# Twenty identity transposes ahead of TensorE's first work in a gated cross-attention and quantised feed-forward block

## The chip, the cores and the metric

The kernel runs on one core of a Trainium2 chip. The metric is the device time of one launch in microseconds, as the median of several runs. Engine names follow the profile: PE is TensorE (matmuls), PEld its weight loads, DVE is VectorE, ACT is ScalarE, POOL is GpSimd, SP is SyncE, which here only issues DMAs.

## The reference, cut to what matters

The input x has 32 batches of 224 rows of 512; each batch has a context of 750 rows of 384. The block is a cross-attention with 16 heads of width 32, then a feed-forward part with quantised activations and weights. Both results are scaled by the tanh of a gate and added to x.

```python
q  = layernorm(x) @ Wq.T ;  k, v = split(ctx @ Wkv.T)
a  = softmax(where(mask_of_query_row, q * 32**-0.5 @ k.T, -1e9))
x1 = x + tanh(g_xattn) * (a @ v)
h  = gelu(bitlinear(layernorm(x1), w1, b1))
y  = x1 + tanh(g_ffn) * bitlinear(h, w2, b2)
```

A masked query row has equal weights over all 750 context rows, so its result is the mean of v. The masked rows stand at the end of a batch. For this input the mask touches only the last quarter (56 rows) of a batch's queries; the kernel tests this on the chip and has a slow path for batches where it isn't so.

## The kernel before

**Phase A** (to about 1377 us) does the attention, one period for each of the 32 batches. In period b PE computes the scores, the transposed probabilities and the weighted sums of batch b, and between these the keys and values of batch b + 1, so that it always has a matmul to issue. The products with the context are split in high and low parts, three matmuls each, to keep the precision of 32 bits. **Phase B** does the feed-forward part in 56 steps of 128 rows.

Every engine has its own instruction stream, written out by hand in the order in which it is to run; they meet only at semaphores. The order on PE is set by the helpers `even`, `odd` and `period` (from L1081) and by `batches` (L230), which runs a first period with b = -1 (only the projection of batch 0), then a hardware loop of eight turns of two periods, `middle`, a second such loop of seven turns, and two periods written out.

What comes ahead of PE's first work, and in its first period:

- SP issues the loads of the first context `y` (L309), of the value half and the key half of `wkv` (L310, L311), of `wq` (L317) and of small things. ACT's queue loads the first pair of x quarters into `xa` (L548, L549).
- POOL builds the identity `ident` (L447 to L449). PE's stream begins with a wait for it (`a_const` at 3, L1003).
- ACT rounds the first `y` to its high part in three pieces (L554; each raises `a_yh`), then the two halves of `wkv` (L558), copies `wq` (L560), takes the tanh of the gates (L562), and copies the transposed x out of PSUM bank 4 (`turned`, L567).
- DVE takes the moments of `xa` (L742, L744), the low parts of `y` (L817), normalises `xa` (L750, L752) and takes the low parts of `wkv` (L823), value half first.
- PE's period -1 is `odd(-1, ...)` with attends off: `turn` (L1005 to L1010) transposes the normalised `xa` into PSUM bank 4; `v_chunk` (L1041 to L1048) is nine matmuls of 512 columns, which wait for the value half of `wkv_l`; `k_half` (L1030 to L1038) is nine matmuls of 374 or 376 columns. The first `k_half` goes to bank 4 too, so it waits for ACT's copy L567 by `pe.wait_ge(last.xe, t + 2 + ONE)`. Then `v_chunk` and `k_half` alternate to the end of the period, with `query` (from L1012) in between.
- SP waits for `turn` before it loads the next pair of x quarters (L331, L314, L315); DVE uses that pair in the moments L742 of the first real period.

PSUM bank 7 holds `ps_rows`, the rows of the attention's result. It is first written by `turn_out` (L1070 to L1073) in period 0.

The semaphores named in `primed` start at 1, the kernel's constant `ONE`; `CC` is 3, so `a_yh` reaches `CC + ONE` = 4 when the three pieces of the first `y` are rounded.

Of the kernel before, what the change touches and what calls it, by code (L numbers as in the profile page):

```python
# [23 lines left out]
def gated_cross_attention_bit_ffn(nc, x, ctx_t, mask_row, mask_col, g_xattn, g_ffn,  # L24
# [7 lines left out]
    DC, CC, FC = D // 128, C // 128, F // 128  # L32
# [27 lines left out]
    with outer:  # L60
        def sem(name):
            return outer.enter_context(nc.semaphore(name))
# [12 lines left out]
        psum = outer.enter_context(nc.psum_tensor("psum", [128, 8, BANK], F32))  # L75
# [5 lines left out]
        ident = sb("ident", [128, 128])  # L81
# [73 lines left out]
        ps_den = psum[0:RM, 6, NG * RP:NG * RP + 2 * NP]  # L155
        ps_w = psum[:, 6, 0:2]
        ps_rows = psum[0:RM, 7, :]

        k_bank = [{(0, 0): 1, (0, 1): 1, (1, 0): 1, (1, 1): 0, (2, 0): 1, (2, 1): 1, (3, 0): 0, (3, 1): 1},
                  {(0, 0): 0, (0, 1): 0, (1, 0): 0, (1, 1): 1, (2, 0): 0, (2, 1): 1, (3, 0): 0, (3, 1): 1}]  # L160
# [8 lines left out]
        a_yh, a_yl, a_yfree = sem("a_yh"), sem("a_yl"), sem("a_yfree")  # L169
# [31 lines left out]
        ONE = 1  # L201
# [25 lines left out]
        def loop(eng, start, end):  # L227
            return nc.Fori(start, end, engines=[eng.engine], hint_back_edge=True)

        def batches(eng, period, middle, first=0):  # L230
            period(-1, 1, -1, False)
            for b in range(2 * first):
                period(b, b, 0, False)
            with loop(eng, first, B // 4) as t:
                for j in range(2):
                    period(eng.snap(2 * t + j), j, t, False)
            middle()
            with loop(eng, B // 4, B // 2 - 1) as t:
                for j in range(2):
                    period(eng.snap(2 * t + j), j, t, True)  # L240
            for j in range(2):
                period(B - 2 + j, j, B // 2 - 1, True)
# [62 lines left out]
        with nc.Block() as block:  # L305
# [696 lines left out]
            def _(pe):  # L1002
# [248 lines left out]
                def middle():  # L1251
                    pe.wait_ge(a_wsum, 1 + ONE)
                    pe.matmul(ps_w, ones[:], w_sum[:], start=True, stop=True).then_inc(a_wmm, 1)
                    pe.wait_ge(a_wmean, 1 + ONE)

                batches(pe, period, middle)

                def slow(b, n):
# [358 lines left out]
```

## Time and profile before

| | |
|---|---|
| median of three runs | 1873.32 us |
| the three runs | 1877.92, 1873.32, 1869.05 us |
| the profiled execution | 1872.22 us |
| its span, first to last instruction | 1870.4 us |
| PE busy in the span | 1807.6 us (97%) |
| mean granted clock of TensorE | 0.988 |

The span leaves out 1.8 us of the execution around the instructions. The profile gives start times from the beginning of the span. In a merged row of the timeline the second number is the time from the first start to the last end. Matmuls overlap in their pipeline, so their own durations are longer than the distance of their starts; where the speed of a stream matters, the starts are to be compared. [...]

### The profile page before, as it was taken

The numbers are of one execution on the slowest core, as the hardware profiler recorded it, in microseconds if no ns is written. First come the engines' busy times: TensorE is split into PE (matmuls) and PEld (weight loads), VectorE is DVE, ScalarE is ACT, GpSimd is POOL, SyncE is SP. The second block draws the span as 40 slices with busy tenths as digits, with TensorE's granted clock in tenths as the row PEclk, the third lists the DMA queues.
The fourth block names the chain that finished last, engine by engine and source line by source line (L and its number), as shares of the span: only waits on it lengthen the run. The fifth ranks groups of instructions, "written<-read, shape, count | busy, mean of one in ns | idle before, by whom it ended". The sixth has DMA issues, their size and how long they took to land. (4 is left out here: it accounts for less than half of the span.)

```text
span 1870.4 us, 46291 instructions
## 1 busy us (share of the span) xinstructions
PE 1807.6 (97%) x16938; PEld 1396.5 (75%) x16995; DVE 1155.2 (62%) x2015; ACT 990.6 (53%) x1639; POOL 791.2 (42%) x1091
## 2 busy tenths in 40 slices
PE   6999999999999999999999999999958999999998
PEld 6888888888888888888888888888834555555554
DVE  3555655555555655555555555555448888888885
ACT  3444444444444443444444444444327888888886
POOL 1134454443344453665556565655444222222222
PEclk9999999999999999999999999999979999999999
DMA  4132222322332222322332222322242222222221
GB/s 157 35 96 85 73 78 73 92 73 80 117 89 78 73 78 75 94 73 78 110 93 83 73 78 73 92 73 78 66 132 66 80 85 81 76 82 84 81 75 45
DMA packets 83697, 154.24 MB, mean 82 GB/s; under 512 B 9726, under 2 KB 24062, under 8 KB 83510
## 3 DMA queue, kind: packets, MB, share of 16 engines
q1 hardware_dynamic: 83310, 153.24, 27.2%
q8 instruction: 33, 0.54, 0.1%
q10 hardware_dynamic: 328, 0.25, 0.1%
q14 instruction: 26, 0.21, 0.0%
HBM read 112.99 MB, written 40.81 MB: 82 GB/s over the span
## 5 line engine op out<-in xcount | busy, mean ns | idle before, releaser
L593 ACT ACTIVATE prob<-psum,nmax 114x750 f32<-114x750 f32 x256 | 225.5, 885 | 268.0 <-DVE nmax L766 268.0
L771 DVE TENSOR_TENSOR k_l<-psum,k_h 128x376 fp32r<-128x376 f32 (+1 forms) x256 | 139.8, 546 | 286.7 <-ACT k_h L584 286.7
L766 DVE TENSOR_REDUCE nmax<-psum 114x1 f32<-114x750 f32 x256 | 228.5, 934 | 80.2 <-PE psum L1025 79.4
L1036 PE MATMUL psum<-y_h,wkv_h 128*128 128x376 f32 (+1 forms) x768 | 276.7, 360 | 1.1 <-DVE q_l L759 1.1
L584 ACT ACTIVATE k_h<-psum 128x376 fp32r<-128x376 f32 (+1 forms) x256 | 123.9, 484 | 280.7 <-PE psum L1036 280.0
L1036 PE MATMUL psum<-y_l,wkv_h 128*128 128x376 f32 (+1 forms) x768 | 255.6, 333 | 0.0
L1036 PE MATMUL psum<-y_h,wkv_l 128*128 128x376 f32 (+1 forms) x768 | 255.4, 333 | 0.0
L1046 PE MATMUL psum<-wkv_h,y_h 128*125 128x512 f32 x576 | 237.8, 413 | 0.7 <-DVE wkv_l L823 0.7
L264 POOL TENSOR_TENSOR f_x<-f_c,f_x 112x512 f32<-112x512 f32 x64 | 76.3, 1193 | 361.0 <-DMA f_c<-vmean_rows 337.6
L1046 PE MATMUL psum<-wkv_l,y_h 128*125 128x512 f32 x576 | 228.8, 397 | 0.0
L1046 PE MATMUL psum<-wkv_h,y_l 128*125 128x512 f32 x576 | 228.0, 396 | 0.0
L1556 PE MATMUL psum<-w_q,xq_t 128*128 128x512 bf16 x894 | 207.3, 386 | 9.5 <-DVE xq_t L1527 9.3
L1056 PEld LDWEIGHTS psum<-ident,prob 114*125 114x125 f32 x1536 | 187.2, 190 | 12.0 <-ACT prob L593 3.3
L1583 PE MATMUL psum<-w_q,hq_t 128*128 128x512 bf16 x842 | 191.1, 379 | 5.1 <-ACT yo L1477 2.2
L1056 PE MATMUL psum<-ident,prob 114*125 114x114 f32 x1536 | 190.2, 274 | 4.8 <-ACT prob L593 4.8
L780 DVE COPY prob_t<-psum 125x342 f32<-125x342 f32 x256 | 128.4, 512 | 104.3 <-PE psum L1056 93.5
L1556 PEld LDWEIGHTS psum<-w_q,xq_t 128*128 128x128 bf16 x896 | 85.0, 99 | 126.4 <-issue 22.3
L1455 ACT ACTIVATE hid<-hid,gelu_in 128x1024 f32<-128x1024 f32 x112 | 128.0, 1144 | 83.8 <-DVE hid L1498 83.5
L459 POOL TENSOR_TENSOR y_l<-y,y_h 128x750 fp32r<-128x750 f32 x93 | 151.0, 1650 | 26.4 <-ACT y_h L579 26.4
L1423 POOL TENSOR_SCALAR cols<-cols 128x1 f32<-128x1 f32 x56 | 10.7, 191 | 346.8 <-ACT junk L1468 346.8
L1583 PEld LDWEIGHTS psum<-w_q,hq_t 128*128 128x128 bf16 x896 | 85.2, 98 | 95.4 <-ACT yo L1477 2.8
L1036 PEld LDWEIGHTS psum<-y_h,wkv_h 128*128 128x128 f32 x768 | 144.6, 188 | 14.6 <-DVE q_l L759 1.5
(120 smaller groups left out, 3372.7 us busy)
## 6 DMA issues: line engine op xcount, KB each, us to landing
y<-in_ctx_t SPq DMA_DIRECT2D x32, 1125.0 KB, 5.7
w_part<-in_w_t SPq DMA_DIRECT2D x32, 512.0 KB, 7.1
x_rows<-f_x SPq DMA_DIRECT2D x64, 224.4 KB, 2.7
x<-x_rows SPq DMA_DIRECT2D x56, 256.5 KB, 2.7
f_x<-in_x SPq DMA_DIRECT2D x64, 224.0 KB, 5.4
out_rows<-yo SPq DMA_DIRECT2D x56, 256.0 KB, 2.1
xq_rows<-f_q SPq DMA_DIRECT2D x64, 112.0 KB, 2.6
xq<-xq_rows SPq DMA_DIRECT2D x56, 128.0 KB, 2.2
```

The costliest lines, as they stand in the source:

```text
L459: pool.tensor_tensor(y_l[:, slot, c, :], y[:, c, :], y_h[:, slot, c, :].bitcast(F32), ALU.subtract).then_inc(a_yl, 1)
L584: act.activation(k_h[:, g, s0:s1], ps_proj[k_bank[par][g, hf]][:, 0:s1 - s0], ACT.Copy).then_inc(a_kh, 1)
L593: act.activation(prob[:, e, :], ps_score[e][0:RP], ACT.Exp, bias=nmax[:, i:i + 1], accum_out=den[:, i:i + 1]).then_inc(p.exp, 1)
L766: dve.tensor_reduce(nmax[:, i:i + 1], ps_score[e][0:RP], AX.X, ALU.max, negate=True).then_inc(p.max, 1)
L771: dve.tensor_tensor(k_l[:, g, s0:s1], ps_proj[k_bank[par][g, hf]][:, 0:s1 - s0], k_h[:, g, s0:s1].bitcast(F32), ALU.subtract).then_inc(a_k ...
L780: dve.tensor_copy(prob_t[:, g % 2, e, MH:MJ, :].rearrange("p j n -> p (j n)"), ps_pt[e][1]).then_inc(p.pd, 1)
L1036: mm = pe.matmul(out_, ws[:, c, w], ys[:, slot, c, s0:s1], start=(c == 0 and n == 0), stop=(c == CC - 1 and n == 2))
L1046: mm = pe.matmul(out_, ys[:, slot, c, mcols], ws[:, c, D:], start=(c == 0 and n == 0), stop=(c == CC - 1 and n == 2))
L1056: mm = pe.transpose(ps_pt[e][hf][:, RP * j:RP * j + RP], prob[:, e, MC * jj:MC * jj + MC], ident[0:RP, 0:RP])
L1455: act.activation(seg, seg, ACT.Gelu, scale=gelu_in[:, 0:1]).then_inc(t_g, 1)
L1556: mm = pe.matmul(ps_h[i][:, BANK * o:BANK * o + BANK], xq_t[:, j % 2, 128 * c:128 * c + 128], w1_q[:, c, at_:at_ + BANK], start=(c == 0), ...
L1583: mm = pe.matmul(ps_y, hq_t[:, (j - LAG) % 2, 128 * c:128 * c + 128], w2_q[:, c, :], start=(c == 0), stop=(c == FC - 1))
```

## The change

PE gets one wait and twenty instructions ahead of its first period. The wait is for the third piece of the first rounded `y` (L554). Each of the twenty transposes takes the 128 by 128 identity in 32-bit floats as its input and also as the matrix that is streamed, and writes to the first 128 columns of PSUM bank 7. No semaphore is raised by them and no instruction reads what they write. Nothing else in the kernel is changed.

```diff
--- before.py
+++ after.py
@@ -155,6 +155,7 @@
         ps_den = psum[0:RM, 6, NG * RP:NG * RP + 2 * NP]
         ps_w = psum[:, 6, 0:2]
         ps_rows = psum[0:RM, 7, :]
+        ps_warm = psum[:, 7, 0:128]
 
         k_bank = [{(0, 0): 1, (0, 1): 1, (1, 0): 1, (1, 1): 0, (2, 0): 1, (2, 1): 1, (3, 0): 0, (3, 1): 1},
                   {(0, 0): 0, (0, 1): 0, (1, 0): 0, (1, 1): 1, (2, 0): 0, (2, 1): 1, (3, 0): 0, (3, 1): 1}]
@@ -1253,6 +1254,9 @@
                     pe.matmul(ps_w, ones[:], w_sum[:], start=True, stop=True).then_inc(a_wmm, 1)
                     pe.wait_ge(a_wmean, 1 + ONE)
 
+                pe.wait_ge(a_yh, CC + ONE)
+                for i in range(20):
+                    pe.transpose(ps_warm, ident[:], ident[:])
                 batches(pe, period, middle)
 
                 def slow(b, n):
```

## Rows read from the trace of the kernel before

**Rows 1.** The page: span, busy time of PE, its granted clock in 40 slices.

```profile
span 1870.4 us, 46291 instructions
...
PE 1807.6 (97%) x16938; PEld 1396.5 (75%) x16995; DVE 1155.2 (62%) x2015; ACT 990.6 (53%) x1639; POOL 791.2 (42%) x1091
...
PEclk9999999999999999999999999999979999999999
```

**Rows 2.** Timeline, all engines, 0 to 24 us: start us, us, what, [idle before, releaser].

```profile
6.71 2.26 ACT L554 ACTIVATE y_h<-y 128x750 fp32r<-128x750 f32 x3 [1.75 <-DMA y<-in_ctx_t]
...
12.45 0.55 DVE L752 TENSOR_SCALAR xa<-xa,x_mv,x_keep 114x512 f32<-114x512 f32 x1
12.91 3.42 DVE L823 TENSOR_TENSOR wkv_l<-w_q,wkv_h 128x1536 fp32r<-128x1536 f32 x2
...
13.10 0.99 PE L1009 MATMUL psum<-ident,xa 114*128 114x114 f32 x4 [13.10 <-DVE xa L752]
...
14.81 0.76 PE L1046 MATMUL psum<-wkv_h,y_h 128*125 128x512 f32 x1 [0.72 <-DVE wkv_l L823]
...
15.03 1.92 ACT L560 ACTIVATE wq_s<-w_q 128x2048 f32<-128x2048 f32 x1 [1.43 <-DMA w_q<-in_wq_t]
...
15.80 0.63 PE L1046 MATMUL psum<-wkv_h,y_l 128*125 128x512 f32 x1
...
16.22 0.63 PE L1046 MATMUL psum<-wkv_h,y_h 128*125 128x512 f32 x1
...
16.94 0.53 ACT L567 ACTIVATE xn_t<-psum 128x456 f32<-128x456 f32 x1
...
18.31 0.39 PE L1046 MATMUL psum<-wkv_h,y_l 128*125 128x512 f32 x1
...
18.54 0.33 PE L1036 MATMUL psum<-y_h,wkv_h 128*128 128x376 f32 x1
...
20.08 0.40 PE L1046 MATMUL psum<-wkv_h,y_h 128*125 128x512 f32 x1
...
22.19 0.34 PE L1036 MATMUL psum<-y_h,wkv_h 128*128 128x374 f32 x1
```

**Rows 3.** Busy time by stretch: length, PE, PEld, DVE, ACT, POOL, PEclk, DMA share, GB/s.

```profile
14.80:18.20 3.40, 3.39 (x8) 2.71 (x9) 1.53 (x1) 2.44 (x3) 0.00 (x0) 1.00 0.81 274
18.60:22.00 3.40, 3.40 (x19) 3.01 (x18) 1.17 (x3) 1.08 (x2) 0.39 (x1) 1.00 0.34 102
```

**Rows 4.** All executions of `turn` (L1009): duration in ns, min/median/max.

```profile
L1009 PE MATMUL psum<-ident,xa x64: 261/261/422, 13.1 to 1262.8; 114*128 114x114 f32 x64
```

**Rows 5.** Timeline: the next use of the x quarters.

```profile
47.36 0.69 DVE L742 BATCH_NORM_STATS2 x_stats<-xa 114x6 f32<-114x512 f32 x1
```

**Rows 6.** Timeline of PE in the last period of phase A.

```profile
1358.75 2.87 PE L1056 MATMUL psum<-ident,prob 114*125 114x114 f32 x12 [0.71 <-ACT prob L593]
1361.41 0.42 PE L1073 MATMUL psum<-ident,o_t 128*57 128x128 f32 x1
...
1366.54 1.78 PE L1056 MATMUL psum<-ident,prob 114*125 114x114 f32 x12 [0.71 <-ACT prob L593]
```

**Rows 7.** Busy time by stretch around the last period, columns as in rows 3.

```profile
1352.90:1356.20 3.30, 2.60 (x15) 2.18 (x16) 0.79 (x2) 0.46 (x1) 1.17 (x1) 0.50 0.76 220
...
1359.60:1363.00 3.40, 2.92 (x15) 2.47 (x16) 1.81 (x4) 0.91 (x2) 2.83 (x5) 0.50 0.00 0
1363.00:1366.50 3.50, 2.83 (x60) 2.08 (x56) 1.91 (x3) 0.99 (x3) 2.64 (x5) 0.50 0.00 0
1366.50:1370.00 3.50, 2.87 (x23) 2.46 (x25) 2.16 (x4) 1.66 (x4) 0.32 (x1) 1.00 0.00 0
```

**Rows 8.** Timeline of PE on leaving the second loop of phase A.

```profile
1307.22 0.27 PE L1025 MATMUL psum<-k_h,q_h 64*114 64x238 f32 x1 [1.58 <-issue]
```

**Rows 9.** Who PE waited for, the longest: us in total, times, longest us.

```profile
PE psum L1575 <- DMA xq<-xq_rows: 15.7, 1, 15.7
...
PE psum L1025 <- issue: 1.6, 1, 1.6
```

## The prediction

> **What bounds the kernel now.** The page comes first [rows 1]: PE is busy for 1807.6 of 1870.4 us, and its clock is low only near slice 30. A change worth anything must shorten PE's own stream, or the 3% in which it stands still. The largest such stall after the start is 15.7 us between the two phases [rows 9], which begins whenever phase A ends, so it moves with PE.
>
> Then the start, the only place that the change touches. In the timeline [rows 2] PE has nothing until 13.10 us. The first real matmuls of `v_chunk` start at 14.81 (the value half of `wkv_l`). Compare the starts: 15.80 and 16.22 are 0.42 us apart for 512 columns, and nine such matmuls run from 14.81 to 18.54, 3.73 us. The next nine of the same shape run from 20.08 to 22.19, 2.11 us. [...] So PE starts at the lower of its two levels and rises near 18.3, where the duration drops from 0.63 to 0.39 us. The granted clock reads 1.00 in both stretches [rows 3], though one holds 8 matmuls and the other 19 in the same 3.4 us: ahead of the first recorded change that column isn't to be believed, and I go by the spacing. The change is aimed at this low stretch.
>
> **The change part by part.**
>
> *The wait.* The third piece of `y` is rounded at 6.71 + 2.26 = 8.97 us [rows 2]. Behind the wait on PE stands only `turn`, which can't start before DVE's L752 releases it near 13.07. Cost 0.
>
> *Twenty transposes.* The nearest rows are the four of `turn`, 114 columns instead of 128, at the lower level: 0.99 us in all [rows 2], the longest single one 0.422 us [rows 4]. Their starts are thus (0.99 - 0.42) / 3 = 0.19 us apart, or 0.21 us for 128 columns. Nineteen steps and a last duration: 19 x 0.21 + 0.42 = 4.4 us, from about 9.0 to 13.4. If none overlapped the one before, 20 x 0.422 = 8.4 us, to 17.4. If they ran at the upper level from the start, half of 4.4, and they would be done by 11.3. I take 4.4, because `turn` has the same kind of operands and nearly their size.
>
> *`turn` moved behind them.* It would start at 13.4 instead of 13.10 and end at 14.4 instead of 14.09. Two things wait for it. ACT's copy L567 runs only at 16.94, behind the copy of `wq` that begins at 15.03 and lasts 1.92 us [rows 2]: 2.5 us of cover. SP's two loads of the next x quarters go out 0.3 us later; DVE reads them at 47.36 [rows 5]. And `v_chunk` starts at 14.81 for DVE's sake, 0.4 us after the new end of `turn`. Cost 0. The cover of 0.4 us is gone if a transpose takes over 0.21 + 0.4 / 20 = 0.23 us.
>
> *PSUM bank 7* is written by nothing else before period 0, after 45 us. No engine is made to wait. Cost 0.
>
> *The clock.* This is the only possible gain. From below it is 0: the transposes don't raise the level, and it rises near 18.3 as before. From above, all nine matmuls at 2.11 us instead of 3.73, a gain of 1.6. Not all of that arrives. The first `k_half` needs PSUM bank 4, from which ACT copies the transposed x, and that copy ends at 16.94 + 0.53 = 17.47, for it stands behind the load of `wq`. `v_chunk` would be done at 14.81 + 2.11 = 16.92, then PE waits for the copy and starts `k_half` at 17.5 instead of 18.54. So the most that arrives is 1.0 us, unless ACT moves too, and nothing here moves it. What comes after is relative to PE: each later stop in period -1 is a copy of a PSUM bank that PE has just filled.
>
> Do transposes raise the level? The last period of phase A is the best place to look. PE is then at 0.50 from 1352.9 to 1366.5, although it is busy 2.60 of 3.30 us at the beginning of this and 2.92 of 3.40 us later [rows 7]. The busiest stretch, 1359.6 to 1363.0, is mostly 32-bit transposes: those of L1056 run from 1358.75 to 1361.62, the one of L1073 to 1361.83 [rows 6]. The level does not rise after it. It rises after 1363.0 to 1366.5, which is less busy (2.83 of 3.50) and has none. Against this, the next stretch has 1.78 us of L1056 [rows 6] at 1.00 and the level does not fall. So transposes are at least enough to keep the upper level, and a stretch of mostly transposes was not enough to reach it. A pure run of 4.4 us is in no row. I take 0.
>
> [...]
>
> **Sum:** 0. The profiled execution was 1872.22 us, 1.1 below the median of three, 1873.32. Nothing is added to either, so the forecast is 1873.3 us. A measurement of this kernel can tell about 0.5% (9.4 us) from no change; its three runs lie 8.9 us apart.
>
> **The rivals.**
>
> *The transposes do raise the level.* For it: they fill PE for 4.4 us without a break, which no stretch of rows 7 does at the lower level, and the level was kept through the 1.78 us from 1366.5. Against it: 1359.6 to 1363.0. Result: -1.0 us, 1872.3. If the level rises in the middle of `v_chunk`, part of that.
>
> *They overrun the cover* (slower). The place is `turn`, and with it `v_chunk` at 14.81; it decides from 0.23 us a transpose. At 0.422 us each, they end at 17.4, `turn` at 18.4, and `v_chunk` starts 3.6 us late: 1876.9, or less by 1.6 if the level had risen meanwhile. For it: weights and streamed matrix are both full 128 by 128. Against it: `turn` loads weights of 128 columns too, and is at 0.19.
>
> *The later instruction stream on PE is displaced.* On leaving the second loop PE stands still for 1.58 us with no releaser but issue [rows 8], a stop that has to do with where the stream jumps, not with data. Forty more instructions (twenty weight loads, twenty matmuls) move everything behind them. Now no turn of a loop shows such a stop on PE: it is there once in the whole trace [rows 9]. Should each of the 13 jumps back in the two loops get one, that is 13 x 1.58 = 20.5 us: 1893.8. Nothing in the profile points to it, beyond the stop being there at all; should the one stop vanish, 1.6 us are gained.
>
> **How the numbers follow.** No effect 0.54; the level raised 0.36; the overrun 0.07; displaced stream 0.03. The first three together lie between -1.6 and +3.6 us, less than the 8.9 us by which equal runs differ, so the range is made of the spread: from the lowest run, 1869.05, less 1.0 for the first rival, to the highest, 1877.92, plus 1.1, about a third of the overrun: 1868 to 1879. Only the displaced stream, or a median off by more than any run shown, leaves the 0.5%: slower 0.03 + 0.01 = 0.04, faster 0.01, within 0.95.
>
> **What the profile after would show.** Twenty matmuls named psum<-ident,ident between about 9.0 and 13.4; a `turn` near 13.4; `v_chunk` at 14.8. If the forecast is right, its nine matmuls still take more than 3 us and the first `k_half` starts near 18.5. If the first rival is right, they take 2.1 us, there is a gap on PE of about 0.5 us whose releaser is ACT's xn_t, and `k_half` starts at 17.5; all later PE starts in period -1 are 1.0 us earlier. If the transposes are slow, `v_chunk` starts after 14.9 with no idle time before it. A new issue stop in each turn of a loop would show the last rival. A median more than 9.4 us away, with none of these, would mean that I missed a mechanism.

## The result, and where the time went

The changed kernel takes 1912.4 us (median of five, 1907.9 to 1914.1) against 1873.3 us: 1.0208 times as long, 95% interval 1.0184 to 1.0232. The forecast was no difference.

The first view is the timeline of PE at the start (start us, us, what, idle before and releaser), which answers to [rows 2].

```profile
8.86 4.14 PE L1259 MATMUL psum<-ident 128*128 128x128 f32 x20 [8.86 <-ACT y_h L555]
13.32 0.58 PE L1010 MATMUL psum<-ident,xa 114*128 114x114 f32 x4 [0.32 <-DVE xa L753]
14.99 0.47 PE L1047 MATMUL psum<-wkv_h,y_h 128*125 128x512 f32 x1 [1.08 <-DVE wkv_l L824]
15.30 0.39 PE L1047 MATMUL psum<-wkv_l,y_h 128*125 128x512 f32 x1
15.53 0.40 PE L1047 MATMUL psum<-wkv_h,y_l 128*125 128x512 f32 x1
...
17.52 0.41 PE L1037 MATMUL psum<-y_h,wkv_h 128*128 128x376 f32 x1 [0.18 <-ACT xn_t L568]
```

The transposes do what they are there for. `turn` takes 0.58 us instead of 0.99, the matmuls of `v_chunk` start 0.23 us apart instead of 0.42, and the first `k_half` starts at 17.52 instead of 18.54, held by ACT's copy of the transposed x. That is the first rival to the digit: 1.0 us is gained and kept, for `middle` starts its matmul at 715.71 instead of 716.67. The level had risen before the last transposes were done. Their durations (ns, min/median/max) are:

```profile
L1259 PE MATMUL psum<-ident x20: 272/421/446, 8.9 to 12.7; 128*128 128x128 f32 x20
```

The loss begins right behind it. Here are the stops of PE from the same view, from the entry of the second loop of phase A on. After those shown there are four more turns with the same pair.

```profile
715.71 0.38 PE L1254 MATMUL psum<-w_sum,ones 128*128 128x2 f32 x2 [1.24 <-DVE w_sum L949]
716.95 0.59 PE L1026 MATMUL psum<-k_h,q_h 64*114 64x512 f32 x4 [0.85 <-DVE gelu_in L960]
721.12 0.54 PE L1026 MATMUL psum<-k_l,q_h 64*114 64x238 f32 x1 [3.27 <-issue]
808.29 0.60 PE L1026 MATMUL psum<-k_h,q_h 64*114 64x512 f32 x4 [1.91 <-DVE k_l L772]
811.26 0.54 PE L1026 MATMUL psum<-k_l,q_h 64*114 64x238 f32 x1 [2.06 <-issue]
897.95 0.60 PE L1026 MATMUL psum<-k_h,q_h 64*114 64x512 f32 x4 [2.04 <-DVE k_l L772]
900.90 0.54 PE L1026 MATMUL psum<-k_l,q_h 64*114 64x238 f32 x1 [2.05 <-issue]
```

At each of the six jumps back PE stops twice: before the first matmul of the loop, and again seven matmuls later. DVE's k_l is named for some of the first stops, but it isn't the cause. PE has been idle since 806.38, and the last k_l that the matmul at 808.29 waits for (L1086, the second of its batch) had begun long before:

```profile
775.85 0.55 DVE L772 TENSOR_TENSOR k_l<-psum,k_h 128x374 fp32r<-128x374 f32 x1 [1.31 <-ACT k_h L585]
```

At other turns the same stop is put down to issue. In the kernel before no jump back has a stop. The kept trace also has the jump instruction itself: at the end of a turn of this loop it takes 0.22 or 0.23 us in the kernel before and 3.3 to 3.7 us in the changed one.

The waits of PE (total us, times, longest) show the sum, to be set beside [rows 9]:

```profile
PE psum L1026 <- issue: 17.8, 9, 3.3
...
PE psum L1026 <- DVE k_l L772: 8.0, 4, 2.1
```

Around each pair the clock falls too. By stretch, columns as in [rows 3]: the first holds the two stops of one turn, the second what follows, and the level is back before 816.

```profile
806.00:811.50 5.50, 1.53 (x12) 0.90 (x12) 2.23 (x5) 0.48 (x1) 0.75 (x2) 0.97 0.35 89
811.50:814.50 3.00, 3.00 (x10) 2.16 (x11) 2.19 (x4) 0.98 (x2) 0.00 (x0) 0.50 1.03 367
814.50:816.00 1.50, 1.50 (x8) 1.19 (x8) 0.21 (x1) 0.19 (x1) 0.00 (x0) 0.95 1.00 205
```

The line of the page that tells what PE waits for is the one of the instruction queue (packets, MB, share of 16 engines). First the kernel before:

```profile
q8 instruction: 33, 0.54, 0.1%
```

and the changed one:

```profile
q8 instruction: 87, 1.43, 0.3%
```

0.54 MB in 33 packets are 16.4 KB each. There are 54 more, nine for each of the six jumps back. The same view for single stretches shows where: in the kernel before this queue has no packet from 110 to 715 us nor from 785 to 1300, that is in seven turns of the first loop and most of the second. The changed kernel has none from 110 to 715 either, but in five turns of its second loop, 808.29 to 1259.33, it has nine a turn:

```profile
q8 instruction: 45, 0.74, 0.7%
```

| stretch of the profiled execution | before | after | difference |
|---|---|---|---|
| start to the matmul of `middle` | 716.7 | 715.7 | -1.0 |
| second loop, first scores to first scores behind it | 587.1 | 629.4 | +42.3 |
| from there to phase B's first matmul | 87.3 | 81.6 | -5.7 |
| phase B | 478.1 | 478.2 | +0.1 |
| span | 1870.4 | 1906.1 | +35.7 |

Of the 42.3 us PE stands still for 25.8: 3.3 at the entry, 12.4 at the six heads and 10.1 at the six second stops. The rest is matmuls at the lower level, with a mean granted clock of 0.97 in the loop instead of 1.00. In the third line 1.6 us are the stop of [rows 8], which is gone, and the rest is less time at 0.50 (mean granted clock 0.90 instead of 0.83).

### The profile page after: what moved, and what is told of

It reads as the page before. It is cut to its first block and busy times, and to the rows that moved or that the text cites. A ratio compares the mean times of both kernels' runs of the same rounds, so it can differ in the third digit from the quotient of the medians.

```text
span 1906.1 us, 46388 instructions
## 1 busy us (share of the span) xinstructions
PE 1825.4 (96%) x17014; PEld 1404.8 (74%) x17015; DVE 1154.4 (61%) x2015; ACT 991.5 (52%) x1639; POOL 791.6 (42%) x1091
## 5 line engine op out<-in xcount | busy, mean ns | idle before, releaser
L1587 PE MATMUL psum<-w_q,hq_t 128*128 128x512 bf16 x896 | 202.6, 379 | 2.2 <-ACT yo L1481 2.2
```

Of the source, the lines that this page charges most:

```text
L1587: mm = pe.matmul(ps_y, hq_t[:, (j - LAG) % 2, 128 * c:128 * c + 128], w2_q[:, c, :], start=(c == 0), stop=(c == FC - 1))
```

## The theory, and what speaks for it beside the trace

In the compiled program PE's loop body has 1843 instructions from the prefetch hint at its head to the jump back, in both loops. The trace counts the same in one turn: 880 weight loads, 880 matmuls and 83 others. Counted in blocks of 256 instructions (my estimate of one packet; what the runs show of it follows below), the head of the first loop is at slot 142 of its block and that of the second at slot 200; the change adds 41 instructions ahead of both (twenty weight loads, twenty matmuls, one wait) and makes that 183 and 241. The slots are counted in the compiled program. The traces show the 41 instructions between them (318 instructions of PE ahead of the first loop's head in the kept trace of the kernel before, 359 in that of the changed one) and, by the packets, which loop is fetched anew.

```
            head of loop 1    head of loop 2    200 + 1843 = 2043  -> 8 blocks (2048)
before          142               200           241 + 1843 = 2084  -> 9 blocks
after           183               241           183 + 1843 = 2026  -> 8 blocks
```

Theory P (place): PE holds eight blocks; a loop that lies on eight is fetched once, one that touches nine is fetched anew in every turn. The eight are my estimate from the packets. In the kernel before, the first turn of the second loop has seven (718 to 802 us), eight with the one that its head came in, and then there is none to 1300; in the changed kernel a turn has nine.

The 256 is an estimate as well. Behind the last jump back the changed kernel has one packet for every 249 instructions of PE in the kept trace (2990 in twelve packets, 1269.38 to 1405.73 us), and in phase B one for every 259 (1294 in five, 1442.74 to 1544.35). The experiments narrow it: with 0, 8 and 63 instructions added the second loop isn't fetched anew, with 24 and 41 it is. So 18 to 54 places of a block don't fit, and if a body of 1843 fits on eight blocks from all others, a block has 256 to 260 instructions.

Theory W (work) is the rival: the transposes themselves cost it, through power, the clock or bank 7.

## The experiments

The filler in all of these is `pe.sem_inc(met_pe, 1)`, an increment of a semaphore that nobody waits for.

**e1, the instructions without the transposes**

```diff
+                for i in range(41):
+                    pe.sem_inc(met_pe, 1)
                 batches(pe, period, middle)
```

> The kernel before with 41 semaphore increments on PE at the place of the change, and no transposes: the same number of instructions, no work for the array. Theory P (place): the 41 instructions move PE's second loop to where its 1843 instructions lie on nine fetch blocks of 256 instead of eight, and every turn pays; the time is that of the changed kernel plus the 1 us that the transposes saved, 1908 to 1916 us, the instruction queue q8 moves some 87 packets instead of 33, and PE stands still twice on issue at each turn of the second loop. Theory W (work): the transposes themselves cost it, by power, clock or a bank of PSUM; then this kernel is at 1873 us with 33 packets.

Measured: 1911.6 us, ratio 1.0211 (1.0195 to 1.0226), 87 packets. Its turns have the pairs of stops of the changed kernel, the first of them almost to the digit (the second stops are 1.0 to 2.1 us here):

```profile
808.28 0.60 PE L1025 MATMUL psum<-k_h,q_h 64*114 64x512 f32 x4 [1.97 <-DVE k_l L771]
...
811.26 0.54 PE L1025 MATMUL psum<-k_l,q_h 64*114 64x238 f32 x1 [2.07 <-issue]
```

Theory W falls: without any transpose the whole loss is there.

**e2, the same between the two loops**

```diff
                     pe.wait_ge(a_wmean, 1 + ONE)
+                    for i in range(41):
+                        pe.sem_inc(met_pe, 1)
```

> The kernel before with the 41 increments between the two loops of phase A instead of ahead of the first. Theory P: only the place of the second loop counts, so 1908 to 1916 us, nothing changed before 716 us, stalls from there. If it is the length of the stream ahead of the first period, or anything at the start, that costs: 1873 us.

Measured: 1914.2 us, 1.0224 (1.0204 to 1.0244), 87 packets, no new stop before 717 us. Nothing at the start matters. The filler here stands on the path, with a stop of 7.4 us on entering the second loop, so its time is a little above that of e1.

**e3 and e4, the heads of PE's loops set to slot 0**

```diff
-            return nc.Fori(start, end, engines=[eng.engine], hint_back_edge=True)
+            slots = {eng.engine: 0} if eng.engine == mybir.EngineType.PE else None
+            return nc.Fori(start, end, engines=[eng.engine], hint_back_edge=True, head_slot=slots)
```

> The kernel before with the head of both PE loops set to slot 0 of a fetch block, nothing else. Theory P: both loops lie on eight blocks as before, 1873 us within 0.3%, 33 packets or one or two more. If setting the heads has a cost of its own (a jump over the padding), it is a few us at most.

> The changed kernel, twenty transposes and all, with the heads of both PE loops at slot 0 of a block. Theory P: the loss is gone, 1 us under e3_heads, so 1872 us, and v_chunk keeps its 2.1 us at the upper clock level. Theory W: still 1912 us.

Measured: e3 1875.0 us, 1.0013 (1.0002 to 1.0024); e4, with all twenty transposes, 1871.9 us, 1.0000 (0.9991 to 1.0009). Both have 34 packets and no stop at any turn: the loss is undone by place alone. e3 is 2.6 us slow for the entry into the second loop. There the trace has one jump more than the kernel before, over the padding, which takes 3.5 us:

```profile
721.62 0.97 PE L1026 MATMUL psum<-k_h,q_h 64*114 64x512 f32 x4 [4.44 <-DVE y_out L962]
```

In the kernel before that wait was 0.85 us, without the jump.

**e5, e6 and e7, 8, 24 and 63 increments** (as e1 but for the number)

> The kernel before with 8 semaphore increments ahead of the first period. In the compiled program the second loop's head moves from slot 200 to 208 of a block of 256; the loader may shift all slots by a constant that isn't known. Theory P (place): all or nothing. If the head is still early enough for 1843 instructions in eight blocks, 33 packets on q8 and 1873 us; if not, 87 packets and 1911 us. Theory G (each added instruction costs): a fifth of 38 us, 1880 us.

> The same with 24 increments, head at slot 224. Theory P: 1873 or 1911 us, nothing between, and 1911 if e5 is there. Theory G: 1895 us.

> The same with 63 increments, more than the change adds: the second head moves past the end of its block, to slot 7 of the next, or to within a few slots of it; the first loop's head goes from 142 to 205. Theory P: both loops lie on eight blocks again, 33 or 34 packets, no stall at the turns, 1873 us. Theory G: 1931 us.

Measured, one run each (so the times are good to a few us only; the packets and stops are clear), beside 1872.5 us for the kernel before: 1874.7 us and 33 packets with 8; 1894.2 us and 87 packets with 24; 1875.1 us and 33 packets with 63. The longer stream is again the fast one, so it is no matter of length. The edge lies between slots 208 and 224 of the compiled program; by the sum above it would be at 205. A shift of 3 to 18 slots between the compiled and the loaded program would explain that; it was not looked at.

That 24 costs only 22 us speaks against "all or nothing" as I had put it. The packets are all or nothing; the wait for them is not. These are two stops of e6:

```profile
1071.84 0.59 PE L1025 MATMUL psum<-k_h,q_h 64*114 64x512 f32 x4 [2.25 <-issue]
1074.45 0.40 PE L1046 MATMUL psum<-wkv_h,y_l 128*125 128x512 f32 x1 [0.67 <-issue]
```

The stop at the head is the same, but the second comes after twelve matmuls of the scores and two of `v_chunk`, not after seven, and is shorter (0.2 to 0.7 us at the turns where it shows, 0.9 to 2.1 in the changed kernel). The head is 17 slots earlier in its block, and seven more matmuls with their weight loads and waits are about that many instructions; so by theory P PE has more work before it needs the next block. e7's 63 increments held the first work of PE back to 16.54 us instead of 13.10, and its `middle` is 2.5 us later than before for that.

**e8, 31 transposes**

```diff
-                for i in range(20):
+                for i in range(31):
                     pe.transpose(ps_warm, ident[:], ident[:])
```

> The changed kernel with 31 transposes instead of 20: 63 more instructions than before, the same places as e7. Theory P: no loss. The transposes take 31 x 0.21 = 6.5 us or less, from 8.9 to about 15, so v_chunk may start 0.2 to 0.6 us late but at the upper clock level, and k_half is held by ACT's copy until 17.5 either way: 1 us under the kernel before, 1871 to 1873 us. Theory W (the work costs it): above 1912 us, by half as much again, 1930 us.

Measured: 1869.9 us against 1872.5, ratio 0.9987 (0.9977 to 0.9997), 33 packets. More of the work that was added, and the loss is gone, with a gain of a tenth of a per cent in its place. The transposes end just in time:

```profile
9.09 5.40 PE L1259 MATMUL psum<-ident 128*128 128x128 f32 x31 [9.09 <-ACT y_h L555]
14.32 0.56 PE L1010 MATMUL psum<-ident,xa 114*128 114x114 f32 x4
14.76 0.47 PE L1047 MATMUL psum<-wkv_h,y_h 128*125 128x512 f32 x1
...
17.72 0.41 PE L1037 MATMUL psum<-y_h,wkv_h 128*128 128x376 f32 x1 [0.61 <-ACT xn_t L568]
```

They took 5.4 us and not 31 x 0.21 = 6.5, because the level rose in the middle of them. PE's busy time in two stretches, for L1259 alone (length, PE, PEld, PEclk, DMA share, GB/s):

```profile
11.00:12.00 1.00, 1.00 (x7) 1.00 (x6) 1.00 1.05 391
13.00:14.00 1.00, 1.00 (x12) 1.00 (x11) 1.00 0.91 223
```

By the starts they are 0.21 us apart up to 12.74 and 0.11 from 12.90 on, and PE had done nothing but transposes. The clock column says 1.00 in both, as it does before the first recorded change.

**e9, 99 increments, so that the first loop is the one that doesn't fit**

> The kernel before with 99 semaphore increments ahead of the first period. Now the first loop's head is at slot 241, where the changed kernel has its second, and the second loop's head at slot 43, where it fits. [...]
```profile
224.63 0.37 PE L1025 MATMUL psum<-k_l,q_h 64*114 64x238 f32 x2 [0.95 <-issue]
310.25 0.85 PE L1025 MATMUL psum<-k_h,q_h 64*114 64x512 f32 x4 [2.49 <-issue]
312.79 0.54 PE L1025 MATMUL psum<-k_l,q_h 64*114 64x238 f32 x2 [1.26 <-issue]
```

The queue shows the difference. In the five good turns a packet starts 2.5 us before the jump back, which then takes 0.4 to 0.5 us. This is the stretch of 3 us ahead of the jump at 395.91:

```profile
q8 instruction: 1, 0.02, 1.8%
```

In the two bad ones, as at all six jumps back of the changed kernel, that stretch has no packet; the next one starts 0.9 to 1.5 us after the jump has begun, and the jump takes 3.6 us or more (3.3 or more in the changed kernel). So the head's block can be asked for ahead of the jump even on nine blocks. Why it was in five turns of this loop and in none of the second is open.

**e10, the changed kernel without the prefetch hint on PE**

```diff
-            return nc.Fori(start, end, engines=[eng.engine], hint_back_edge=True)
+            return nc.Fori(start, end, engines=[eng.engine], hint_back_edge=eng.engine != mybir.EngineType.PE)
```

> The changed kernel without the prefetch hint on PE's loops; their places are those of the changed kernel but for one instruction, so the second loop still lies on nine blocks. Theory P with a hint that works: without it each turn of the second loop waits longer for the head of the loop, so above 1912 us by 6 x 1 to 2 us, 1918 to 1925. If the hint does nothing once the loop doesn't fit: 1912 us again.

Measured: 1930.3 us in its one run, 150 packets. The time is above my range and the reason is another. The second loop is as it was: from its first jump back to its last, five turns take 90.2 us each in both kernels (830.82 to 1281.75 here, 808.29 to 1259.33 in the changed kernel). It is the first loop that now pays, though it lies on eight blocks: 63 packets more, nine for each of its seven jumps back, and a stop at each head.

```profile
131.59 0.60 PE L1026 MATMUL psum<-k_h,q_h 64*114 64x512 f32 x4 [2.13 <-issue]
...
217.25 0.59 PE L1026 MATMUL psum<-k_h,q_h 64*114 64x512 f32 x4 [1.95 <-DVE k_l L772]
```

So the hint is worth some 25 us in the first loop, which lies on eight blocks (`middle` at 741.46 instead of 715.71, of which 0.5 is there before the loop), and nothing in the second, which lies on nine. A reading that fits: without a hint the block behind the loop is fetched as the ninth and pushes out the head. That was not tested by itself.

**e11 and e12, both loops placed as in e8 by increments at the very start of PE's stream**, ahead of its wait for the identity, where PE has nothing to do: 63 and no transposes, and 22 beside the twenty transposes.

```diff
+                for i in range(63):
+                    pe.sem_inc(met_pe, 1)
                 pe.wait_ge(a_const, 3)
```

> The kernel before with 63 increments at the very start of PE's stream, where they cost nothing because PE has no work until 13 us, and no transposes. Both loops lie where e8 had them. It separates place from clock: by theory P the place alone brings the 1.6 us stop on leaving the second loop and the low clock behind it, some 3 us, so 1869.5 to 1871.5 us, with v_chunk at the lower level as before (3.7 us). If the whole gain of e8 came from the transposes, this kernel is at 1872.4 us.

> The change as it was, twenty transposes, with 22 increments at the very start of PE's stream so that both loops lie where e8 had them. Theory P: e11 less 1.0 us, as the profile of the changed kernel shows for the first period; 1868.5 to 1871 us. Theory W: 1912 us.

Measured beside 1871.0 us: e11 1869.4 us, 0.9991 (0.9982 to 1.0001); e12 1869.8 us, 0.9997 (0.9986 to 1.0007); 33 packets each. By the median neither the place alone nor the transposes on top can be told from the kernel before, nor from each other. The profiles can at the start: `middle` is at 717.8 in e11, 716.0 in e12 and 716.7 in the kernel before. Further on they differ by more than the place of the loops explains: in both, the stop of [rows 8] is gone, but the second loop is 1.6 to 1.8 us longer, the rest of phase A 5 to 6 us shorter and phase B almost 3 us longer. The cause of these shifts was not tested. e12 shows the clock from another side:

```profile
8.87 4.50 PE L1261 MATMUL psum<-ident 128*128 128x128 f32 x20 [8.87 <-ACT y_h L555]
13.20 0.99 PE L1012 MATMUL psum<-ident,xa 114*128 114x114 f32 x4
14.86 0.47 PE L1049 MATMUL psum<-wkv_h,y_h 128*125 128x512 f32 x1 [0.67 <-DVE wkv_l L824]
15.17 0.40 PE L1049 MATMUL psum<-wkv_l,y_h 128*125 128x512 f32 x1
```

All twenty transposes and `turn`, 0.99 us, are still at the lower level, `v_chunk` runs at the upper one from its first matmul, and PE has again done nothing but transposes. The moment of the rise thus differs between kernels, after twenty of them or in their midst.

The lowest ratio is that of e8, 0.9987, whose interval lies just below 1: a tenth of a per cent. It can't be told from e11 and e12.

## Why the prediction was wrong

**The sum left out the place of what follows.** The step that failed is the rival "the later instruction stream on PE is displaced". I named it, with the stop of [rows 8] for evidence, and then gave it 0.03 with the words that nothing in the profile points to it. Two things did. The page has 33 packets of 16.4 KB on the instruction queue, too few for thirteen jumps back over a body of more than seven such packets, unless the body stays where it is. And the body's length and head were there to be counted: 200 + 1843 = 2043 of 2048, five slots short of the edge (by e5 and e6, 8 to 23 short), against 41 instructions added. The block of 256 in that count is an estimate, which the runs put at 256 to 260; that a loop on eight is fetched once (33 packets), and one on nine anew (87), is what the packets show.

**Its price** was 13 x 1.58 = 20.5 us for both loops. It is 42.3 us in one: at each of six jumps a stop of 1.9 to 2.2 us and one of 0.9 to 2.1, 3.3 us at the entry, and 16.5 us of low clock around them, which I had not priced. The line (L1025, now L1026) and the releaser (issue) were as written.

**The clock term** was wrong as well. I took 0; the first rival's -1.0 us came true, with its mechanism: about 2.2 us for `v_chunk` for a forecast of 2.1, a gap put down to ACT's xn_t, `k_half` at 17.5. The stretch from 1359.6 to 1363.0 [rows 7] was mixed, with gaps for waits; a pure run of transposes was enough: in e8 the starts of 32-bit transposes of 128 by 128 go from 0.21 us apart to 0.11 with nothing else on PE, and in e12 `v_chunk` is at 0.23 us from its second matmul on with only transposes ahead of it.

**What held.** The wait for `y` costs nothing. Twenty transposes at the lower level take 4.5 us (e12) for a forecast of 4.4; the 4.14 of the changed kernel has the rise of the clock in it. `turn` at 13.3 for 13.4 is luck: the transposes had ended at 13.00 and it waited for DVE's xa. PE was idle for 1.08 us before `v_chunk`, so the cover sufficed. The range was built from the spread of equal runs, and that is why it could not hold a mechanism that I had myself put at 20 us.

## What to carry to other kernels

In this kernel instructions added ahead of a large loop were paid where the loop landed, not where they stand: 39 us for 41 increments (e1). If a body of PE is about as long as this one (1843 instructions, nine packets), count its length and the slot of its head, and compare the packets of the instruction queue before and after: nine more for each jump back was the sign here. A few idle instructions where the engine waits anyway put the loop right (22 in e12, 33 packets). Aligning its head did so too (34 packets), at 3.4 to 3.6 us more on the way into the second loop; by their medians e4 and e12 can't be told apart.

## What was not expected of the hardware

- A loop body on eight blocks had no packet after its first turn (33 in the whole run); on nine, it had nine in every turn (87). There, with the prefetch hint, a packet started 2.5 us ahead of the jump back in five of seven turns of the first loop (e9) and in none of the six of the second (the changed kernel).
- Without the hint a body on eight blocks was fetched anew too: 63 more packets and some 25 us at seven jumps back (e10, one run).
- The second stop was the shorter the later in the turn it came: 0.9 to 2.1 us after seven matmuls (the changed kernel), 0.2 to 0.7, or none, after fourteen (e6).
- Transposes alone brought TensorE to its upper clock level (0.11 us from start to start for 128 columns instead of 0.21): in e8 between the starts at 12.74 and 12.90 after a first one at 9.09, in e12 some time between 14.2 and 14.9 after 8.87.
